# Hadamard transforms of length 8192 done in two passes through memory, with 16 gate and up tiles per token group on its own

**Profiler page.** One profiled execution on the slowest core, in us unless ns is written; L12 is line 12 of the kernel. 1 busy time (PEld: TensorE's weight loads), 2 busy tenths in 40 slices (PEclk: granted clock), 3 DMA queues, 4 the chain that ended last, 5 costly groups with the idle time before them and its releaser, 6 DMA issues.

```text
span 2325.8 us, 30890 instructions; the slowest of 8 cores (2315.7 to 2325.8 us)
## 1 busy us (share of the span) xinstructions
PE 2170.4 (93%) x10648; PEld 1012.5 (44%) x10648; DVE 1200.4 (52%) x1677; ACT 1268.6 (55%) x1340; POOL 77.0 (3%) x140
## 2 busy tenths in 40 slices
PE   4899999999799899999999999999987899999998
PEld 2444445554444344444444444444433344444443
DVE  4664143545656676444444444426677768660026
ACT  4633564434355678877765555556456854750131
POOL 1000000000000010000000000000000000000000
PEclk9999999999999999999999999999999999999999
DMA  8668799878792588998888989865467546722345
GB/s 284 214 235 249 200 245 266 235 173 225 170 230 86 172 305 299 342 341 309 305 302 298 325 302 324 302 232 185 155 231 235 165 130 231 268 77 73 109 163 217
DMA packets 92342, 535.59 MB, mean 230 GB/s; under 512 B 10845, under 2 KB 11101, under 8 KB 37918
## 3 DMA queue, kind: packets, MB, share of 16 engines
q1 hardware_dynamic: 62574, 441.23, 55.2%
q0 software_dynamic: 13488, 63.02, 11.9%
q10 hardware_dynamic: 16128, 29.37, 4.1%
HBM read 529.48 MB, written 37.75 MB: 244 GB/s over the span
## 4 chain that ended last, share of the span: by engine, by line
PE 73%; DVE 11%; issue 6%; ACT 5%; DMA 4%; DVEq 0%; ACTq 0%; SPq 0%; POOLq 0%
PE ps L1016 33%; PE ps L1024 15%; PE ps L965 5%; PE ps L797 4%; PE ps L818 4%; PE ps L902 2%; PE ps L763 2%; DVE P L1474 2%; PE ps L688 2%; PE ps L738 2%; DVE P L1397 2%; PE ps L775 1%; ACT wfb L1807 1%; DMA wfb<-wut 1%; DMA wq_s<-wq 1%
## 5 line engine op out<-in xcount | busy, mean ns | idle before, releaser
L1016 PE MATMUL ps<-xq,tq 128*128 128x512 bf16 x4096 | 900.9, 382 | 15.8 <-DVE P L1557 5.5
L1016 PEld LDWEIGHTS ps<-xq,tq 128*128 128x128 fp8e4 x4096 | 402.3, 98 | 508.9 <-issue 36.6
L1807 ACT ACTIVATE wfb<-wfb,is_col 128x2048 int8<-128x2048 f32 x192 | 381.8, 1995 | 177.2 <-DMA wfb<-wut 91.9
L1608 ACT ACTIVATE wfb<-wfb 128x2048 f32<-128x2048 f32 x173 | 329.3, 1904 | 134.6 <-DMA wfb<-wdt 50.0
L1024 PE MATMUL ps<-tq,P 128*128 128x512 fp8e4 x1664 | 368.1, 382 | 12.8 <-ACT P L1818 7.4
L1365 DVE TENSOR_SCALAR tq<-wfb 128x2048 fp8e4<-128x2048 int8 x176 | 214.6, 1221 | 157.9 <-PE ps L1024 84.0
L1024 PEld LDWEIGHTS ps<-tq,P 128*128 128x128 bf16 x1664 | 163.3, 98 | 213.6 <-issue 21.5
L1564 DVE SCALAR_TENSOR_TENSOR P<-ps,s,P 128x512 f16<-128x512 f32 x128 | 96.1, 751 | 253.2 <-PE ps L1016 253.0
L1906 ACT ACTIVATE sig_scr<-P 128x512 f16<-128x512 f16 x128 | 78.6, 623 | 156.8 <-DVE P L1557 147.5
L1557 DVE TENSOR_TENSOR P<-ps,bc_g 128x512 f16<-128x512 f32 x128 | 88.0, 687 | 143.8 <-PE ps L1016 143.6
L965 PE MATMUL ps<-P,hi_t 128*128 128x512 f16 x640 | 146.9, 380 | 12.1 <-ACT P L1847 6.1
(11 more groups left out here) (200 smaller groups left out, 1938.0 us busy)
## 6 DMA issues: line engine op xcount, KB each, us to landing
wfb<-wgt SPq DMA_DIRECT2D x128, 1024.0 KB, 8.4
wfb<-wut SPq DMA_DIRECT2D x128, 1024.0 KB, 8.9
wfb<-wdt SPq DMA_DIRECT2D x128, 1024.0 KB, 6.5
tq<-tern_d ACTq DMA_DIRECT2D x64, 256.0 KB, 2.7
tern_gu<-tq POOLq DMA_DIRECT2D x48, 256.0 KB, 7.3
tq<-tern_gu ACTq DMA_DIRECT2D x48, 256.0 KB, 4.0
xin<-x_pre SPq DMA_DIRECT2D x8, 1024.0 KB, 8.9
wk_f<-wk SPq DMA_DIRECT2D x8, 1024.0 KB, 15.4
```

The source lines that it names most:

```text
L1016: mm = t.matmul(out=ps[k % 4][:, 0:512], lhsT=tq[e.slot][:, j, :], rhs=xq[g][:, j, :], start=(j == 0), stop=(j == 15))
L1608: s.activation(out=w, in_=w, func=AF.Abs, accum_out=scol[:, j.col:j.col + 1]).then_inc(s_wab, 1)
L1807: s.activation(out=w.bitcast(I8T)[:, 0:D], in_=w, func=AF.Copy, scale=is_col[:, m:m + 1]).then_inc(s_wsc, 1)
```

**Timings so far.**

| what | before |
|---|---|
| time, median of 2 runs (lowest to highest) | 2327.26 us (2326.54 to 2327.97) |
| the profiled execution's own time | 2327.36 us |
| its span on the slowest core | 2325.8 us |
| spans of the 8 cores | 2315.7 to 2325.8 us |
| TensorE (PE) busy | 2170.4 us, 93% |
| ScalarE (ACT) busy | 1268.6 us, 55% |
| VectorE (DVE) busy | 1200.4 us, 52% |
| DMA traffic of a core | 535.59 MB, mean 230 GB/s |
| share of PE in the chain that ended last | 73% |

**Reference program.**

```python
def fwht(x): ...                      # Walsh-Hadamard transform of the last axis, times 1/sqrt(n)
def act_quant(x):                     # per token: scale = 127 / max|x|, round, clip, / scale
    ...
def weight_quant(w):                  # scale = mean|w| over the whole matrix, round to -1, 0, 1
    ...
def h_bitlinear(x, w):
    xq = act_quant(fwht(x))
    wq = weight_quant(w)
    return jnp.einsum('bsh,oh->bso', xq, wq)

x = x + _layernorm(attention(_layernorm(x)))       # gated linear attention, D = 2048
h = _layernorm(x)
gate = h_bitlinear(h, w_gate)         # 2048 -> 8192
up = h_bitlinear(h, w_up)             # 2048 -> 8192
y = x + _layernorm(h_bitlinear(silu(gate) * up, w_down))   # 8192 -> 2048
```

**Patch.** The long transform becomes a product of two smaller ones. As soon as an up tile is done for a group, one 128x128 Hadamard matmul is run on it in place, with ScalarE bringing the result back (`first_pass`, `first_out`, two steps after the tile). Four finished tiles are stored to memory (`save_hidden`, 512 KB). When all 64 are stored, they are loaded again in another order of rows (`load_hidden`, 8 loads of 1 MB), and one matmul with the Kronecker product of a 64-point Hadamard matrix and a 2x2 identity completes each block (`second_pass`, `second_out`, 16 quads of 4 matmuls and 4 evictions). The butterflies of the long transforms and their absolute values on ScalarE are gone; VectorE clears the sign bits itself (`magnitude`). The down weights are laid out to match. `NS` goes from 24 to 16, so `NGU` goes from 176 to 160 and the last 32 gate and up steps are group 1's alone; the middle steps have five load slots instead of six; ten more weight sums are done during the attention; and the short transform of group 1 is packed into fewer steps. By the formulas of `Long`, the maxima of group 0 are broadcast at step 153 at the earliest (seven before the first down step), those of group 1 at step 185 at the earliest (23 before their use at step 208).

```diff
-NS = 24
+NS = 16
-SUMS_ATT = "av" * 5 + "v" * 14 + "a" * (10 + 8 + 40 + 10)
+SUMS_ATT = "av" * 5 + "v" * 14 + "a" * (10 + 8 + 40 + 20)
...
-T8, T9 = FIRST_C + 1, NGU + 2
+LAG = 2
+LAST_1 = [FIRST_C - 1 + LAG, NGU - 1 + LAG]
...
-        slots = (0, 1, 2, 3, 4, 5) if 5 <= s < FIRST_C - 2 else (0, 1, 2)
+        slots = (0, 1, 2, 3, 4) if 5 <= s < FIRST_C - 2 else (0, 1, 2)
         if FIRST_C - 2 <= s < FIRST_C + 24:
-            slots = (0, 1, 2, 4, 5) if s < FIRST_C + 8 else (0, 1, 2, 5)
+            slots = (0, 1, 2, 4) if s < FIRST_C + 8 else (0, 1, 2)
...
+class Long:
+    def __init__(self, n, last, vfree, afree, base):
...
+        self.t_load = [last + 2 + q // 4 for q in range(nq // 2)]
+        self.had = [last + 4 + q for q in range(nq)]
+        self.t_max = [None] + [self.had[j] + 1 for j in range(1, nq)]
+        self.t_fold = max(self.t_max[-1], STEP_SUM[2]) + 1
+        self.t_col, self.t_bc = self.t_fold + 2, self.t_fold + 3
...
-    Transform(1, 4, 4, 5, lambda t: 2.0, lambda t: 1.7, (32, 4, 4, 3, 2, 4),
-              ([-12, -8, -4, 0], [-1, -1, 1, 2], [1, 2, 3, 4])),
-    Transform(2, 16, 2, T8, lambda t: 5.8 if t < T8 + 16 else 2.7, lambda t: 2.3,
-              (48, 8, 8, 6, 4, 8)),
-    Transform(3, 16, 2, T9, lambda t: 5.8 if t < T9 + 16 else 3.1, lambda t: 2.3,
-              (112, 24, 24, 21, 5, 24))]
+    Transform(1, 4, 4, 4, lambda t: 3.0, lambda t: 2.1, (32, 4, 4, 3, 2, 4),
+              ([-12, -8, -4, 0], [-1, -1, 0, 1], [0, 1, 2, 3]), per=2),
+    Long(2, LAST_1[0], lambda t: 2.7, lambda t: 2.3, (4, 8)),
+    Long(3, LAST_1[1], lambda t: 3.1, lambda t: 2.3, (5, 24))]
...
+        def first_pass(g, oc, k):
+            u = HB["first", g, oc]
+            t.wait_ge(s_gue, k + 1)
+            t.wait_ge(s_hbe, u - 2)
+            t.matmul(out=ps[4 + u % 3][:, 0:512], lhsT=hpm_t[:, 0:128], rhs=P2[g][:, oc, :],
+                     start=True, stop=True).then_inc(s_hb, 1)
+
+        def second_pass(g, q):
+            t.wait_ge(s_hld[q // 2], 16 * (g + 1))
+            for i in range(4):
+                u = HB["second", g, q] + i
+                t.wait_ge(s_hbe, u - 2)
+                t.matmul(out=ps[4 + u % 3][:, 0:512], lhsT=hk_t, rhs=P2[g][:, 4 * q + i, :],
+                         start=True, stop=True).then_inc(s_hb, 1)
...
+        def magnitude(x, j):
+            S, w = SLOTS[x.n], written[x.n]
+            v.wait_ge(s_hbe, HB["second", x.n - 2, j] + 4)
+            own.need(w.get(x.M))
+            for i in ((0, 1) if j == 1 else (j,)):
+                A = x.A[i % 2]
+                own.need(w.get(A))
+                w[A] = own(v.tensor_scalar(out=S[A].bitcast(U16), in0=S[i].bitcast(U16),
+                                           scalar1=0x7fff, scalar2=None, op0=OP.bitwise_and,
+                                           op1=OP.bypass))
+            own.need(w[A])
+            tok = own(v.tensor_tensor(out=S[x.M], in0=S[x.A[0]] if j == 1 else S[x.M],
+                                      in1=S[x.A[j % 2]], op=OP.max))
+            w[x.M], w[x.A[0]], w[x.A[1]] = tok, tok, tok
...
+        def first_out(g, oc):
+            u = HB["first", g, oc]
+            s.wait_ge(s_hb, u + 1)
+            s.activation(out=P2[g][:, oc, :], in_=ps[4 + u % 3][:, 0:512],
+                         func=AF.Copy).then_inc(s_hbe, 1)
+
+        def second_out(g, q):
+            for i in range(4):
+                u = HB["second", g, q] + i
+                s.wait_ge(s_hb, u + 1)
+                s.activation(out=P2[g][:, 4 * q + i, :], in_=ps[4 + u % 3][:, 0:512],
+                             func=AF.Copy).then_inc(s_hbe, 1)
+
+        def save_hidden(g, q):
+            s.wait_ge(s_hbe, max(HB["first", g, 4 * q + i] for i in range(4)) + 1)
+            s.dma_start(out=hid_d[g][q * 512:(q + 1) * 512, :].rearrange("(j p) f -> p j f", p=128),
+                        in_=P2[g][:, 4 * q:4 * q + 4, :]).then_inc(s_hst[g], 16)
+
+        def load_hidden(g, q):
+            s.wait_ge(s_hst[g], 16 * 16)
+            s.dma_start(out=P2[g][:, 8 * q:8 * q + 8, :],
+                        in_=hid_d[g].rearrange("(p t) f -> p t f", t=64)[:, 8 * q:8 * q + 8, :]
+                        ).then_inc(s_hld[q], 16)
...
-            if step < -13 and step % 2:
+            if step < -13:
                 sum_some(1)
...
-            f(inp["L0_ffn_w_down"]).T.reshape(16, 4, 128, 4, 512).transpose(3, 0, 2, 1, 4)
+            f(inp["L0_ffn_w_down"]).T.reshape(128, 16, 4, 4, 512).transpose(3, 1, 0, 2, 4)
```

More of the change, by code:

```diff
@@ L11 @@
 I8T = mybir.dt.int8
+U16 = mybir.dt.uint16
 AF = mybir.ActivationFunctionType
@@ L185, in entry_table @@
         dma = max(dma, pe - 8.0) + (JOB + COPY * (oc < NS) if new else COPY)
-        pe = max(pe, dma - 8.0) + 3.45 * len(grps) + (3.6 if T8 <= s < T8 + 16 else 0.0)
+        pe = max(pe, dma - 8.0) + 3.45 * len(grps) + (
+            0.9 if LAST_1[0] + 4 <= s < LAST_1[0] + 20 else 0.0)
+        dma += 0.42 * len(grps) * (kind == "u") + 27.0 * (s == LAST_1[0] + 2)
         assert NS % 8 == 0
@@ L253, with __init__ @@
 class Transform:
-    def __init__(self, n, nq, rot, t_had, vfree, afree, base, prep=None, lag=1):
+    def __init__(self, n, nq, rot, t_had, vfree, afree, base, prep=None, lag=1, per=1):
         self.n, self.nq = n, nq
         self.t_stats, self.t_xh, self.t_tr = prep or ([], [], [])
-        self.had = [t_had + q for q in range(nq)]
+        self.had = [t_had + q // per for q in range(nq)]
         self.out = [nq + q if q < rot else q - rot for q in range(nq)]
@@ L320, in __init__ @@
         self.t_end = t
+class Long:
+    def __init__(self, n, last, vfree, afree, base):
+        nq = 16
+        self.n, self.nq, self.idx = n, nq, list(range(nq))
+        self.t_stats, self.t_xh, self.t_tr, self.pairs = [], [], [], []
+        self.spare, self.M, self.A = nq, nq + 1, [nq + 2, nq + 3]
+        self.free = [self.spare, self.M] + self.A
+        self.b_bc, self.b_q = base
+        self.t_load = [last + 2 + q // 4 for q in range(nq // 2)]
+        self.had = [last + 4 + q for q in range(nq)]
+        self.t_abs = [None] * nq
+        self.t_max = [None] + [self.had[j] + 1 for j in range(1, nq)]
+        self.t_fold = max(self.t_max[-1], STEP_SUM[2]) + 1
+        self.t_col, self.t_bc = self.t_fold + 2, self.t_fold + 3
+        t = self.t_bc
+        self.t_q, self.t_qc = [], []
+        vb, ab = vfree(t), afree(t)
+        while len(self.t_qc) < nq:
+            while len(self.t_q) < nq and vb > 0 and (len(self.t_q) < 4 or
+                                                     len(self.t_qc) > len(self.t_q) - 4):
+                self.t_q.append(t)
+                vb -= 2.4
+            while len(self.t_qc) < len(self.t_q) and ab > 0 and self.t_q[len(self.t_qc)] <= t:
+                self.t_qc.append(t)
+                ab -= 2.0
+            t += 1
+            vb, ab = vfree(t), afree(t)
+        self.t_end = t
 XF = [
@@ L329, with pass_table @@
                [-20 + 2 * c for c in range(4)]), 0),
-    Transform(1, 4, 4, 5, lambda t: 2.0, lambda t: 1.7, (32, 4, 4, 3, 2, 4),
-              ([-12, -8, -4, 0], [-1, -1, 1, 2], [1, 2, 3, 4])),
-    Transform(2, 16, 2, T8, lambda t: 5.8 if t < T8 + 16 else 2.7, lambda t: 2.3,
-              (48, 8, 8, 6, 4, 8)),
-    Transform(3, 16, 2, T9, lambda t: 5.8 if t < T9 + 16 else 3.1, lambda t: 2.3,
-              (112, 24, 24, 21, 5, 24))]
-assert XF[0].t_end <= 0 and XF[1].t_end < FIRST_1 and STEP_SUM[1] > XF[1].t_bc + 2
+    Transform(1, 4, 4, 4, lambda t: 3.0, lambda t: 2.1, (32, 4, 4, 3, 2, 4),
+              ([-12, -8, -4, 0], [-1, -1, 0, 1], [0, 1, 2, 3]), per=2),
+    Long(2, LAST_1[0], lambda t: 2.7, lambda t: 2.3, (4, 8)),
+    Long(3, LAST_1[1], lambda t: 3.1, lambda t: 2.3, (5, 24))]
+def pass_table():
+    first, saves, unit, done = {}, {}, {}, {}
+    for s, (kind, oc, grps) in enumerate(STEPS_GU):
+        for g in grps if kind == "u" else ():
+            first.setdefault(s + LAG, []).append((g, oc))
+            done[g, oc // 4] = s + LAG + 1
+    for (g, q), s in sorted(done.items(), key=lambda x: (x[1], x[0])):
+        saves.setdefault(s, []).append((g, q))
+    u = 48
+    for s in range(NSTEP):
+        for g, oc in first.get(s, ()):
+            unit["first", g, oc] = u
+            u += 1
+        for x in XF[2:]:
+            if s in x.had:
+                unit["second", x.n - 2, s - x.had[0]] = u
+                u += 4
+    return first, saves, unit
+FIRST_AT, SAVE_AT, HB = pass_table()
+assert XF[0].t_end <= 0 and XF[1].t_end <= FIRST_1 and STEP_SUM[1] > XF[1].t_bc + 2
 DOWN_FIRST = STEP_SUM[2] + 2 < XF[2].t_col
@@ L387, in build @@
     c_k = din("c_k", [128, 768])
-    c_hf = din("c_hf", [128, 384])
+    c_hf = din("c_hf", [128, 512])
     c_f = din("c_f", [128, 272])
@@ L393, in build @@
     tern_d = nc.dram_tensor("tern_d", [64 * 128, D], FP8, kind="Internal").ap()
+    hid_d = [nc.dram_tensor(f"hid{g}", [I8, GA], FP16, kind="Internal").ap() for g in range(NG)]
```

(37 more changed lines are left out.)

**After the run.** Change in run time: +2.6%.

The changed kernel takes 2387 us where the kernel before takes 2327 us: the ratio is 1.0262 with a 95% interval of 1.025 to 1.0275. The profiled execution took 2386.12 us, with a span of 2384.6 us on its slowest core (2367.2 to 2384.6 us over the eight).

A forecast was written before the change was run, and what follows sets the result against it. The prediction took TensorE to bound the kernel where the change acts. Its terms, 55 + 28 - 26 - 10 - 5 - 2 = 40 us of gain, led to a forecast of 2285 us, with a range of 2252 to 2318.

The forecast's parts named there:

- Matmuls removed: In the two long transforms, 512 matmuls become 256; removing 256 on a full TensorE saves 55 us.
- DMA: From group 0's last tile to its down blocks' end, 94 MB take 290 us beside 304 us of matmuls: costs 10 us.
- Hand-overs: At the first down steps and 1960 to 1980 us, earlier maxima recover 28 of 32 us lost.
- Evictions: In the second pass, each of 32 quads waits 0.8 us for ScalarE to free a bank: costs 26 us.
- Less room for the short transform: The short transform has less room: costs 5 us.
- five load slots: Five load slots in the middle stage: costs 2 us.
- The other side: Hidden loads, crowding weight loads, stall down steps some 50 us more: about 2335 us; chances 0.50 within 2%, 0.06 slower.

**Why the prediction was wrong.**

**The outcome and its cause.** The change was to bring 2285 us and brought 2387 us. It did remove 256 matmuls, worth 55 us, but it put four new stalls on TensorE's path, 113 us of lost time more. The largest is the trip of the hidden tensor through memory: without its store and reload (the mixing between partitions left out) the changed kernel took 2343 us, by the spans 43 us less (2341.5 against 2384.6 us); with the other three stalls mended, leaving it out brought the kernel from 2320 to 2260 us, 60 us. So the trip eats most or all of what the shorter transform saves. The other three were each shown by mending it alone. Ten more weight sums during the attention's output projection cost 27 us in that stage (155.1 instead of 182.3 us without them) and 23 us of the span. Two quantisations of a tile in one step cost 27 us (2359 us with one). The second pass's four matmuls in a row on three PSUM banks (the buffers that TensorE fills and ScalarE empties) cost 21 us (2365 us with the four split into two pairs half a step apart). With the last three mended together the kernel took 2320 us, which the measurement cannot tell from the 2327 us before; only with all four does it stand clear, at 2260 us, and that kernel does not compute the whole reference.

**Matmuls removed, forecast -55 us: right.** 10648 weight loads became 10392, at 0.2159 us each 55.3 us. (The prediction's terms add up to 40 us less, which is 2287 us; it says 2285.)

**DMA, forecast +10 us: the step that failed most.** The prediction compared 290 us of traffic with 304 us of matmuls over the whole stretch from the end of group 0's tiles to the end of its down blocks, and concluded that nearly all of it fits. Averages don't show that the 8 MB of a group must arrive between two dependent stages, and that small tiles are issued behind it. The plan of the diff gives the reload two steps of 16 matmuls, 7 us, before the first quad; the 8 MB alone need about 26 us at 328 GB/s (an estimate from the rate beside the second reload), and the last of them landed 42 and 49 us after the first was issued. In 1870 to 1890 us the DMA engines were full (share 1.00, 328 GB/s) and TensorE did 47 weight loads of 93. A ternary tile of 256 KB lands in 2.7 us as a rule. Of the three in the rows below, one was issued before the second reload and took 7.5 us; the two issued behind it took 44.8 and 25.0 us, and TensorE waited 15.2 us for the first of these. With 9.2 us for such a tile at the first reload and 2.9 and 10.7 us for hidden tiles, that makes 38 us of waits. In the trace the issues of 1860 to 1935 us read (KB each, median us to landing):

```profile
wfb<-wdt SPq DMA_DIRECT2D x9, 1024.0 KB, 12.1
P<-hid ACTq DMA_DIRECT2D x8, 1024.0 KB, 28.0
tern_d<-tq POOLq DMA_DIRECT2D x7, 256.0 KB, 9.5
tq<-tern_d ACTq DMA_DIRECT2D x3, 256.0 KB, 25.0
```

Measured cost: 43 us, and 60 us once the other stalls no longer covered it.

**Hand-overs, forecast -28 us: no gain in the changed kernel, as new stalls cover it.** The prediction read the time lost at and behind the first down steps as the price of maxima that are ready just before their use, and counted on the steps of slack that the new table gives them. The maxima were indeed ready earlier: those of group 0 were broadcast 50 us before the first down step instead of 7 us, those of group 1 96 us before their use instead of 8 us. But the lost time in the three stages around the transforms rose from 61.5 to 137.7 us. The prediction did not look at what stands in the new steps: two quantisations of 2.28 us beside gate and up evictions in a step of 3.45 us. Before the change, 16 matmuls of a transform stood beside 32 of the steps and stretched them; by the counts, the shorter transform took that cover away (no run tests this by itself). One quantisation a step gave 27 us back. With all four stalls mended the same three stages lost 39.0 us, 22 us less than before the change, so much of the 28 us may have been there under the stalls; no run tests the hand-over alone. One part of the reading was wrong all the same: the 8 us lost at 1960 to 1980 us were no wait for maxima. The trace of before has for 1900 to 2040 us

```profile
PE ps L1024 <- ACT P L1818: 7.4, 1, 7.4
```

which is a wait for ScalarE to empty a bank between two blocks of the down projection. It grew to 10.8 us with the change and fell to 2.5 us with one quantisation a step.

**Evictions, forecast +26 us: right in kind and size.** The prediction gave each of the 32 quads 0.8 us of waiting for ScalarE. The waits of the second pass for ScalarE sum to 30 us, 19 of them in eight quads where a first-pass matmul had just taken one of the three banks, which the prediction did not count. In pairs, 21 us came back; one wait for a tile behind the reload grew from 9.2 to 16.0 us meanwhile, and took part of the gain.

**Extra sums in the attention, not in the forecast: +27 us in their stage, +23 us of the span.** The diff has them and the prediction puts no price on them and gives no reason. In the trace ScalarE runs its instructions in the order of the program: with three load slots and a sum in each step, a sum waited up to 11.9 us for its tile, 26.4 us in all, and the evictions of the output projection waited behind it.

**Less room for the short transform, forecast +5 us, and five load slots, +2 us: the sum is right.** All gate and up stages together lose 7 us more. The 16 steps of group 0 alone lost 12.3 us, where 24 steps lost 11.3 us before. When group 1 joins, TensorE waits 4.4 us for ScalarE to deliver its converted input. The trace shows this; no run tested either term, and nothing in the trace points to the five slots.

**The other side** was named rightly (the hidden loads stall the down steps, about 2335 us), but at half the size: 2335 us is still within 2% of 2327 us, and slower by over 2% got a chance of 6%, and the reload stood alone in it. Four stalls of 20 to 45 us each, each plausible from the diff, deserved more together.

**What the notes say of it.** The Trainium skill, page "DMA: Bandwidth & Descriptors", section "Issuing engines are not separate DMA queues", says that DMAs started by different engines end up on the same 16 DMA engines and interleave. The trace agrees: beside the second reload, which ScalarE issues, weight tiles that the sync engine issues landed in 12.1 us instead of 7.6 us, the median of the whole run. The same page, section "Queues, rings and completion order", says that each DMA engine takes the descriptors of one ring in ring order. The trace agrees: the ternary tiles are issued by ScalarE behind the reload, and those issued from 1670.3 to 1693.1 us all landed between 1706.6 and 1709.3 us, one after another, right behind the last hidden tile (1706.0 us). In the second reload the tile issued last landed 44.8 us after its issue, while stores of the same size on GpSimd's queue landed in 9.5 us. So most of the delay of the small tiles is their place in the queue, and a smaller part shared bandwidth. A run with them on another queue was not made, so what that would gain stays open.

**What to carry to other kernels.**

A trip through memory between two dependent stages is not covered by spare bandwidth on average: ask which transfer must end before the next matmul, what small loads are issued behind it, and whether there is other work for the time of the whole reload. When matmuls are taken away from steps that also carry work of other engines, recompute each step: what was hidden under them can become the step's length. Work that an engine does "in idle time" and that waits for a load delays every eviction behind it in the program.

**What the runs showed of the hardware.**

- Behind the long waits of the stages around the long transforms TensorE ran its next matmuls at 0.43 us instead of 0.216 us each (eight of them behind the 4.0 us at 1739 us, six behind the 15.2 us at 1929 us), the lower of the two clock levels, 1.2 instead of 2.4 GHz; behind the five waits of 2.06 us there it did not. The five stalled windows of 20 us had a granted clock of 0.66 to 0.85. The Trainium skill, page "TensorE: Matmul & The Clock Gate", section "What's actually happening", gives the same two levels; the trace's ratio of 2 agrees.
- A load of 256 KB took 2.7 us from issue to landing as a rule, and 25.0 and 44.8 us when issued behind 8 MB on the same queue. Stores of 256 KB on another queue took 9.5 us at that time.
- Two causes of delay can cover each other. Apart, pairs and no reload gave 21 and 43 us; the reload alone was worth 60 us when pairs and the other edits stood.
